# Two attentions whose turned maxima and turned outputs are copied out of PSUM by ScalarE

## The chip, the cores and the metric

One core of one Trainium2 chip runs the whole program. The metric is the device time of one launch in microseconds (us). The engines are called PE (TensorE; PEld is its loading of weights), DVE (VectorE), ACT (ScalarE), POOL (GpSimd) and SP (SyncE, which issues the DMAs here).

## The reference

Input x is 4 batches of 1024 tokens of 128 features, in fp32. Four residual blocks follow each other:

```python
x = x + attn_a(layernorm(x))     # causal, 16 heads of 8 features, rope, w_qkv, w_proj
x = x + ffn(layernorm(x))        # 8 experts, top 2, square(relu)
x = x + attn_b(layernorm(x))     # not causal, 16 heads, biases
x = x + ffn(layernorm(x))
# in both attentions:
p = softmax(q @ k.T / sqrt(8))
o = p @ v
```

## The kernel before

Each attention (`attend`, tiles aa_* for the causal one, ab_* for the other) works on one *quad* of 4 heads of one batch at a time: 4 quads for each of 4 batches, 16 in all. For a quad there are two passes over the scores. The first pass ("max") computes scores with queries on the partitions into a bank of psA (PE, L1215), and DVE reduces each bank of 128x512 to row maxima (L1146; on diagonal blocks of the causal attention L1141 adds the mask too). The maxima of a quad are negated (L1153), split in three bf16 parts by POOL, turned by PE (`turn_max`, L1223), copied out of psA by DVE (L1156), sent by SP to DRAM and back into three rows of Q (L1004, L1008), so that the second pass subtracts them inside the matmul. The second pass ("scores", L1262) goes to psB, ACT takes the exponential (L1111), and "weigh" (L1284) multiplies with the values into psO, 9 rows per head, of which the ninth is the sum. ACT copies psO to out_T (L1090); PE turns it (`turn_out`, L1230), and DVE takes the reciprocal of the sums (L1163) and scales (L1165) into out_n. Once in a batch out_n is turned (`turn_batch`, L1238, copied by DVE at L1173) and multiplied with the output weights (`project`, L1245, added to X by DVE at L1178).

All of this runs from one list of steps, made by `quad_steps`, that each engine goes through in order. A quad has 16 groups g in ab and 10 in aa. In each group PE does: weigh of the group two before, then any turn step, then about half of the group's max steps (they belong to the next quad, or the one behind it), the scores in two steps x = 0 and x = 1 of two exponentials each, and the other max steps. In most groups of ab that is two max steps, 8 score matmuls, two max steps; in this text the four are called A, B, C, D. The last two quads of an attention have fewer max steps or none, since nothing follows.

psA has three banks (`MAX_SLOTS = 3`). Every step of USES (max, turn_max, turn_out, turn_batch, project) takes the next one in turn, and PE waits for the release of the step three before. In the kernel before, DVE releases all of them, with semaphore `a_free`.

The queue of ACT in a group is: copy of psO if it is due, two exponentials, two exponentials. SP waits for the copied maxima and then issues the store and two loads.

Of the kernel before, what the change touches and what calls it, by code (L numbers as in the profile page):

```python
# [776 lines left out]

def quad_steps(causal, previous, project, ahead):

    lead = 0.38 if causal else 0.28
    groups = [(h, kbs) for h in range(2) for kbs in key_blocks(causal, h)]  # L790
    half = sum(h == 0 for h, _ in groups)
    costs = [blocks_of(causal, group)[1] for group in groups]
    units = max_units(causal)
    at = [0.0]
    for u in units:
        at.append(at[-1] + u[2] * u[5] + 60)
    at = [x / at[-1] for x in at]
    steps, done, turn_at = [], 0.0, None
    following = [(by, k, at[k] + by - 1 - lead) for by in (1, 2) for k in range(len(units))]
    following = [f for f in following if f[0] <= ahead and 0 <= f[2] < 1]  # L800
    for g in range(len(groups)):

        if g >= LATE:
            steps.append(("weigh", g - LATE, 0))
        elif previous:
            steps.append(("weigh", len(groups) + g - LATE, 1))

        if previous and g == 2:
            steps.append(("turn_out", 1, 1))
        if g == half + 2:  # L810
            steps.append(("turn_out", 0, 0))
        if project and g in (3, 4):
            steps.append(("turn_batch", g - 3))
        if project and g in (5, 6):
            steps.append(("project", g - 5))
# [24 lines left out]


class Round:


    def __init__(self, plans, base, per_round):
        self.plans, self.base, self.per_round = plans, base, per_round
        self.start = {r: sum(uses(plans[x]) for x in plans if x < r) for r in plans}

    def ready(self, b, r, use):

        return b * self.per_round + (self.base + self.start[r] + use)

    def slot(self, r, use):
        return (self.start[r] + use) % MAX_SLOTS

    def freed(self, b, r, use):

        at = self.start[r] + use
        if at >= MAX_SLOTS:
            return b * self.per_round + (self.base + at + 1 - MAX_SLOTS)  # L860
        return b * self.per_round + self.base if self.base else None


def attend(nc, outer, name, causal, X, next_norm, V, Q, K, qk_parts, stored, late_stores, loaded, w_out, bias_out,
# [11 lines left out]
    with ExitStack() as ctx:  # L876
# [6 lines left out]
        def sem(n):  # L883
# [9 lines left out]
        out_T = sb("out_T", [P, 2, CHUNK], F32)  # L893
        inverse = sb("inverse", [P, 2, CT, QUAD], F32)
        out_n = sb("out_n", [P, KB, C], F32)
# [10 lines left out]
        a_ready = sem("a_ready")  # L906
        a_free = sem("a_free")
        b_ready = sem("b_ready")
        exp_done = sem("exp_done")
# [7 lines left out]
        rows_loaded = sem("rows_loaded")  # L917
        inverted = sem("inverted")
        x_stored = sem("x_stored")
        x_loaded = sem("x_loaded")  # L920
# [10 lines left out]

        first_plan = first_steps(causal) + quad_steps(causal, False, False, 2)
        round_plans = {r: quad_steps(causal, True, r == QUADS, 2) for r in range(1, QUADS + 1)}
        last_plans = {r: quad_steps(causal, True, False, min(2, QUADS - 1 - r)) for r in range(1, QUADS)}
        last_plans[QUADS] = [("weigh", G - LATE + n, 1) for n in range(LATE)] + [
                             ("turn_out", 1, 1),
                             ("turn_batch", 0), ("turn_batch", 1), ("project", 0), ("project", 1)]
        PER_ROUND = sum(uses(x) for x in round_plans.values())
        first = Round({0: first_plan}, 0, 0)
        middle = Round(round_plans, uses(first_plan), PER_ROUND)  # L940
        end = Round(last_plans, uses(first_plan), PER_ROUND)

# [28 lines left out]
        def _(sp):  # L971
# [15 lines left out]
            def quad(rnd, b, r):  # L987
# [10 lines left out]
                for step in rnd.plans[r]:  # L998
                    use += step[0] in USES
                    if step[0] == "turn_max":  # L1000

                        sp.wait_ge(a_free, rnd.ready(b, r, use))
                        q = (r + step[1]) % QUADS
# [11 lines left out]
        def _(pool):  # L1015
# [10 lines left out]
            def split_maxima(b, r):  # L1026
# [14 lines left out]
                                   ALU.subtract).then_inc(max_step, 1)  # L1041

            copy_values(0, 0)

            def quad(rnd, b, r):
                unit = 0
                for step in rnd.plans[r]:
                    if step[0] == "scores":
                        unit += 2
# [30 lines left out]
        def _(act):  # L1080
# [3 lines left out]
            def copy_out(rnd, b, r, h, back):  # L1084
# [5 lines left out]
                act.copy(out_T[:, h, :], psO[:, :]).then_inc(out_copied, 1)  # L1090

            def quad(rnd, b, r):
                unit = 0
                if rnd is end and r == QUADS:
                    copy_out(rnd, b, r, 1, 1)
                    next_root(act, 0, 0)
                for step in rnd.plans[r]:
                    if step[0] != "scores":
                        continue
# [9 lines left out]
                    for _ in range(2):  # L1109
                        act.wait_ge(b_ready, b * (QUADS * U) + (r * U + unit + 1))  # L1110
                        act.activation(weights[:, weight_slot(b, r, unit), 0:n], psB[:, unit % SCORE_SLOTS, 0:n],  # L1111
                                       ACT.Exp, scale=SCALE).then_inc(exp_done, 1)
                        unit += 1

            rounds(act, quad)

        @block.vector
        def _(dve):
# [4 lines left out]
            def quad(rnd, b, r):  # L1123
# [3 lines left out]
                for step in rnd.plans[r]:  # L1127
                    kind = step[0]
                    if kind not in USES:
                        continue  # L1130
                    bank = psA[:, rnd.slot(r, use), :]
                    use += 1

                    dve.wait_ge(a_ready, rnd.ready(b, r, use))
                    if kind == "max":
# [15 lines left out]
                        if step[2] == len(units) - 1:  # L1151
                            dve.wait_ge(a_free, rnd.ready(b, r, use))
                            dve.tensor_reduce(neg_max[:, s, :], maxima[:, s, :, :], AX.X, ALU.max, negate=True  # L1153
                                              ).then_inc(neg_ready, 1)
                    elif kind == "turn_max":
                        dve.tensor_copy(max_rows[0:PARTS * QUAD * KB, (r + step[1]) % 2, :],  # L1156
                                        bank[0:PARTS * QUAD * KB, 0:P // 2].bitcast(BF16)).then_inc(a_free, 1)
                    elif kind == "turn_out":

                        _, h, back = step  # L1160
                        q = (r - back) % QUADS
                        y = bank.rearrange("p (t j w) -> p t j w", t=CT, j=QUAD)
                        dve.reciprocal(inverse[:, h, :, :], y[:, :, :, D]).then_inc(inverted, 1)  # L1163
                        dve.wait_ge(inverted, b * (2 * QUADS) + (2 * (r - back) + h + 1))
                        dve.tensor_tensor(  # L1165
                            out_n[:, CT * h:CT * (h + 1), q * QUAD * D:(q + 1) * QUAD * D]
                            .rearrange("p t (j d) -> p t j d", d=D),
                            y[:, :, :, 0:D], inverse[:, h, :, :].unsqueeze(3).broadcast_to([P, CT, QUAD, D]),
                            ALU.mult).then_inc(a_free, 1)
                        if rnd is end and r == QUADS:  # L1170
                            next_invert(dve, 0, 0)
                    elif kind == "turn_batch":
# [10 lines left out]
        def _(pe):  # L1183
# [3 lines left out]
            def quad(rnd, b, r):  # L1187
                use = unit = 0
                turned = {}
                for step in rnd.plans[r]:  # L1190
                    kind = step[0]
                    if kind in USES:
                        if rnd.freed(b, r, use) is not None:

                            pe.wait_ge(a_free, rnd.freed(b, r, use))
                        bank = psA[:, rnd.slot(r, use), :]
                        use += 1
# [28 lines left out]
                    elif kind == "turn_out":  # L1226
# [4 lines left out]
                        mm.then_inc(a_ready, 1)  # L1231
                        out_use = use
                    elif kind == "turn_batch":

                        if step[1] == 0:
                            pe.wait_ge(a_free, rnd.ready(b, r, out_use))
                        for u in range(CT):
# [3 lines left out]
                    elif kind == "project":  # L1241

                        pe.wait_ge(a_free, rnd.ready(b, r, turned[step[1]]))
                        for u in range(CT):
# [285 lines left out]
```

## Time and profile before

| | us |
|---|---|
| median of 3 runs | 1657.75 (1656.58 to 1658.26) |
| the profiled execution | 1654.9 |
| its span | 1653.2 |
| PE busy | 1523.0 (92%) |
| DVE busy | 1378.6 (83%) |
| ACT busy | 1130.9 (68%) |
| POOL busy | 248.0 (15%) |

The span is cut by stage: the first projection up to about 85 us, attention aa to 575, experts fa to 712, second projection pb to 783, attention ab from there to 1515, experts fb to the end. The mean granted clock of TensorE over the span is 0.954. Busy time of PE has modelled ends, so that a PE shown busy can still have waited inside a matmul's record; the distance between starts is the safer reading.

### The profile page before, as it was taken

The page shows a single profiled execution, that of the slowest core. Times are in us where ns is not written, and L with a number is a line of the kernel's source. Part 1 is how long each engine was busy: PE and PEld are TensorE (multiplying, and loading weights), DVE is VectorE, ACT ScalarE, POOL GpSimd, SP SyncE. Part 2 cuts the span into 40 slices and gives each one's busy share as a digit, 9 for nine tenths or more (in the row PEclk, how much of TensorE's full clock was granted, in tenths as well). Part 3 has the DMA queues.
Part 4 walks back from the last instruction along what each step waited for, and adds up shares of the span by engine and source line. Part 5 has one row for each costly group of instructions (what it writes and reads, how often), then busy time and mean ns, then how long its engine had stood idle before and what let it go on. Part 6 is the DMA issues. An engine that isn't in the chain of part 4 may idle for free. (4 is left out here: it accounts for less than half of the span.)

```text
span 1653.2 us, 33327 instructions
## 1 busy us (share of the span) xinstructions
PE 1523.0 (92%) x11648; PEld 640.3 (39%) x11648; DVE 1378.6 (83%) x3454; ACT 1130.9 (68%) x2232; POOL 248.0 (15%) x401
## 2 busy tenths in 40 slices
PE   5589999999999899972999999999999999998998
PEld 3323343343343367641123333333333333323766
DVE  6698988888988178882999999999999999933787
ACT  4407766767767677762068887888788877887775
POOL 5602222222212211152002000000000000001110
PEclk9759999999999999996589999999999999999999
DMA  5421111211110000046801111111111111000000
GB/s 155 147 70 31 39 53 33 60 32 56 37 48 14 2 2 1 0 65 116 161 1 32 31 31 31 31 31 31 31 31 31 31 31 31 2 3 1 14 19 20
DMA packets 100994, 65.56 MB, mean 40 GB/s; under 512 B 62744, under 2 KB 85656, under 8 KB 100848
## 3 DMA queue, kind: packets, MB, share of 16 engines
q1 hardware_dynamic: 100848, 63.66, 17.2%
q8 instruction: 85, 1.39, 0.4%
q14 instruction: 61, 0.50, 0.1%
HBM read 46.06 MB, written 17.56 MB: 38 GB/s over the span
## 5 line engine op out<-in xcount | busy, mean ns | idle before, releaser
L1146 DVE TENSOR_REDUCE ab_maxima<-ab_psA 128x1 f32<-128x512 f32 x1024 | 631.8, 683 | 7.5 <-PE ab_psA L1215 6.8
L1111 ACT ACTIVATE ab_weights<-ab_psB 128x512 f32<-128x512 f32 x1024 | 527.8, 604 | 131.7 <-PE ab_psB L1262 131.6
L1111 ACT ACTIVATE aa_weights<-aa_psB 128x512 f32<-128x512 f32 (+1 forms) x640 | 303.1, 562 | 126.8 <-PE aa_psB L1262 126.2
L1215 PE MATMUL ab_psA<-K,Q 64*128 64x512 bf16 x1024 | 271.2, 403 | 23.3 <-DVE ab_maxima L1120 20.5
L1262 PE MATMUL ab_psB<-Q,K 64*128 64x512 bf16 x2048 | 274.8, 377 | 0.6
L1284 PE MATMUL ab_psO<-ab_weights,ab_values 128*9 128x512 f32 x2048 | 267.8, 595 | 0.4 <-ACT ab_weights L1111 0.4
L1146 DVE TENSOR_REDUCE aa_maxima<-aa_psA 128x1 f32<-128x512 f32 (+2 forms) x384 | 222.9, 639 | 30.1 <-PE aa_psA L1215 29.7
L1215 PEld LDWEIGHTS ab_psA<-K,Q 64*128 64x128 bf16 x1024 | 77.4, 94 | 310.1 <-DVE ab_maxima L1146 260.8
L1215 PE MATMUL aa_psA<-K,Q 64*128 64x512 bf16 (+3 forms) x768 | 180.9, 344 | 8.2 <-DVE aa_maxima L1141 6.0
L1262 PE MATMUL aa_psB<-Q,K 64*128 64x512 bf16 (+3 forms) x1536 | 174.3, 325 | 0.2
L1284 PE MATMUL aa_psO<-aa_weights,aa_values 128*9 128x512 f32 (+3 forms) x1536 | 153.8, 487 | 15.1 <-ACT aa_weights L1111 12.0
L1141 DVE CUSTOM_DVE_ANT_0 aa_psA<-aa_psA,mask_row 128x384 f32<-128x384 f32 (+1 forms) x256 | 152.2, 653 | 3.5 <-PE aa_psA L1215 3.4
L1262 PEld LDWEIGHTS ab_psB<-Q,K 64*128 64x128 bf16 x2048 | 112.2, 94 | 95.9 <-ACT ab_weights L1111 22.3
L1058 POOL TENSOR_SCALAR_AFFINE_SELECT aa_weights<-aa_weights 128x512 f32<-128x512 f32 x128 | 79.7, 634 | 299.5 <-ACT aa_weights L1111 299.5
L1215 PEld LDWEIGHTS aa_psA<-K,Q 64*128 64x128 bf16 x768 | 59.8, 96 | 113.2 <-DVE aa_maxima L1141 49.7
L1262 PEld LDWEIGHTS aa_psB<-Q,K 64*128 64x128 bf16 x1536 | 83.2, 94 | 44.7 <-ACT aa_weights L1111 10.8
L672 DVE SCALAR_TENSOR_TENSOR X<-fb_psY,fb_weight,X 128x128 f32 (+1 forms) x256 | 72.1, 345 | 20.3 <-PE fb_psY L706 18.8
L672 DVE SCALAR_TENSOR_TENSOR X<-fa_psY,fa_weight,X 128x128 f32 (+1 forms) x256 | 72.0, 344 | 20.2 <-PE fa_psY L706 18.9
L706 PEld LDWEIGHTS fa_psY<-w_sb,fa_hidden 128*128 128x128 f32 x512 | 65.6, 191 | 38.0 <-DVE X L672 16.1
L706 PEld LDWEIGHTS fb_psY<-w_sb,fb_hidden 128*128 128x128 f32 x512 | 65.7, 191 | 37.6 <-DVE X L672 16.1
L1032 POOL CAST ab_max_parts<-ab_neg_max 128x32 bf16<-128x32 f32 x16 | 3.4, 210 | 480.9 <-DVE ab_neg_max L1153 480.9
L706 PE MATMUL fa_psY<-w_sb,fa_hidden 128*128 128x128 f32 x512 | 69.0, 278 | 2.9 <-ACT fa_hidden L584 2.9
(153 smaller groups left out, 1457.8 us busy)
## 6 DMA issues: line engine op xcount, KB each, us to landing
Q<-q_parts_b SPq DMA_DIRECT2D x288, 32.0 KB
K<-k_parts_b SPq DMA_DIRECT2D x288, 32.0 KB
Q<-q_parts_a SPq DMA_DIRECT2D x64, 96.0 KB
K<-k_parts_a SPq DMA_DIRECT2D x64, 96.0 KB
q_parts_a<-qk_split SPq DMA_DIRECT2D x24, 128.0 KB, 2.5
k_parts_a<-qk_split SPq DMA_DIRECT2D x24, 128.0 KB, 2.4
q_parts_b<-qk_split SPq DMA_DIRECT2D x24, 128.0 KB, 2.8
k_parts_b<-qk_split SPq DMA_DIRECT2D x24, 128.0 KB, 3.2
```

The costliest lines, as they stand in the source:

```text
L672: dve.scalar_tensor_tensor(x, psY[:, e % YS, flat(u)], weight[:, k % 2, u, e:e + 1], x, ALU.mult, ALU.add).then_inc(added, 1)
L706: mm = pe.matmul(psY[:, n % YS, flat(u)], hidden[:, n % HS, flat(u)], W["w2"][:, n % E, :], start=True, stop=True)
L1032: pool.tensor_copy(max_parts[:, s, 0, :], neg_max[:, s, :]).then_inc(max_step, 1)
L1058: pool.affine_select(out=w, in_=w, pattern=[[0, QUAD], [1, P]], compare_op=ALU.is_ge, fill=0.0, base=0, channel_multiplier=-1).then_inc(ma ...
L1111: act.activation(weights[:, weight_slot(b, r, unit), 0:n], psB[:, unit % SCORE_SLOTS, 0:n], ACT.Exp, scale=SCALE).then_inc(exp_done, 1)
L1141: dve.tensor_tensor_reduce(bank[:, 0:n], bank[:, 0:n], mask_row[:, CHUNK - n:CHUNK], 1.0, NEG, ALU.add, ALU.max, maxima[:, s, j * KB + qt, ...
L1146: dve.tensor_reduce(maxima[:, s].rearrange("p (j t) h -> p j t h", t=KB)[:, j:j + pairs, qt, half:half + 1], bank[:, 0:pairs * n].rearrang ...
L1215: mm = pe.matmul(bank[:, xx * n:(xx + 1) * n], span(Q[q], 0, e, x + xx, P * qt, P), span(K[q], 0, e, x + xx, CHUNK * half, n), start=xx == ...
L1262: mm = pe.matmul(psB[:, (unit + e) % SCORE_SLOTS, at:at + CHUNK - n0], span(K[q], n, e, x, P * kb, P), span(Q[q], n, e, x, CHUNK * h + n0, ...
L1284: mm = pe.matmul(psO[32 * j:32 * j + VW, n0:CHUNK], values[:, (r - back) % 2, QUAD * kb + j if causal else KB * j + kb, :], weights[:, uni ...
```

## The change

`turn_max` and `turn_out` banks are now read by ACT (`BY_SCALAR`). ACT copies the turned maxima to max_rows, and the turned outputs, unscaled and with their sums, to a new tile out_y. The copy stands in ACT's queue behind the two exponentials of the first scores step that follows the turn step; only in the first quad's `turn_max` and in the last round of the attention is it done at its own place. ACT releases these banks with a new semaphore `a_copied`, on which PE and SP now wait. DVE takes reciprocals for half a batch (all 16 heads of 512 tokens) at once from out_y, and POOL multiplies (`normalise`). `turn_batch` and `project` stand three groups later, at groups 6 and 7, and 8 and 9. The list of steps has otherwise the same order.

```diff
-def quad_steps(causal, previous, project, ahead):
+def quad_steps(causal, previous, project, ahead, last=False):
...
+        if last and g == half + 4:
+            steps.append(("normalise", 0))
+        if project and g == 4:
+            steps.append(("normalise", 1))
+        if project and g in (6, 7):
+            steps.append(("turn_batch", g - 6))
+        if project and g in (8, 9):
+            steps.append(("project", g - 8))
...
+BY_SCALAR = ("turn_max", "turn_out")
...
+            def normalise(rnd, b, r, h):
+                pool.wait_ge(inverted, 2 * b + h + 1)
+                if b:
+                    pool.wait_ge(a_ready, turned_ready[b - 1])
+                pool.tensor_tensor(
+                    out_n[:, CT * h:CT * (h + 1), :].rearrange("p t (j d) -> p t j d", d=D),
+                    out_y[:, CT * h:CT * (h + 1), :, 0:D],
+                    inverse[:, CT * h:CT * (h + 1), :].unsqueeze(3).broadcast_to([P, CT, HEADS, D]),
+                    ALU.mult).then_inc(normalised, 1)
...
+            def copy_turned(rnd, b, r, step, use):
+                bank = psA[:, rnd.slot(b, r, use - 1), :]
+                act.wait_ge(a_ready, rnd.ready(b, r, use))
+                if step[0] == "turn_max":
+                    act.copy(max_rows[0:PARTS * QUAD * KB, (r + step[1]) % 2, :],
+                            bank[0:PARTS * QUAD * KB, 0:P // 2].bitcast(BF16)).then_inc(a_copied, 1)
+                else:
...
+                    act.copy(out_y[:, CT * h:CT * (h + 1), QUAD * q:QUAD * (q + 1), :],
+                             bank.rearrange("p (t j w) -> p t j w", t=CT, j=QUAD)[:, :, :, 0:VW]
+                             ).then_inc(a_copied, 1)
...
                 for step in rnd.plans[r]:
+                    use += step[0] in USES
+                    if step[0] in BY_SCALAR:
+                        if rnd is end and r == QUADS or rnd is first and step == ("turn_max", 0):
+                            copy_turned(rnd, b, r, step, use)
+                        else:
+                            turned.append((step, use))
                     if step[0] != "scores":
                         continue
...
                         act.activation(weights[:, weight_slot(b, r, unit), 0:n], psB[:, unit % SCORE_SLOTS, 0:n],
                                        ACT.Exp, scale=SCALE).then_inc(exp_done, 1)
                         unit += 1
+                    while turned:
+                        copy_turned(rnd, b, r, *turned.pop(0))
...
-                        if rnd.freed(b, r, use) is not None:
-                            pe.wait_ge(a_free, rnd.freed(b, r, use))
+                        at = rnd.ready(b, r, use)
+                        if at >= MAX_SLOTS and order[at - MAX_SLOTS] in BY_SCALAR:
+                            pe.wait_ge(a_copied, rnd.by_scalar(b, r, use + 1 - MAX_SLOTS))
+                        elif at >= MAX_SLOTS:
+                            pe.wait_ge(a_free, rnd.by_vector(b, r, use + 1 - MAX_SLOTS))
```

## Rows read from the trace of the kernel before

**Rows 1.** Busy time by stretch, twelve quads of ab; columns named in the header.
```profile
core 0: us, PE busy (x) PEld busy (x) DVE busy (x) ACT busy (x) POOL busy (x), PEclk, DMA share, GB/s
868.00:1382.00 514.00, 512.71 (x4021) 167.60 (x4020) 496.45 (x853) 406.22 (x793) 23.95 (x67) 1.00 0.16 30
```

**Rows 2.** Timeline, PE, an ordinary group of ab: start us, us, work, count [idle before].
```profile
1024.93 1.05 PE L1284 MATMUL ab_psO<-ab_weights,ab_values 128*9 128x512 f32 x8
1025.91 0.39 PE L1215 MATMUL ab_psA<-K,Q 64*128 64x512 bf16 x2
...
1027.00 0.47 PE L1215 MATMUL ab_psA<-K,Q 64*128 64x512 bf16 x2
1027.40 1.05 PE L1284 MATMUL ab_psO<-ab_weights,ab_values 128*9 128x512 f32 x8
```

**Rows 3.** Timeline, PE, a group of ab with a turned output.
```profile
1030.85 0.66 PE L1230 MATMUL ab_psA<-ident,ab_out_T 128*128 128x128 f32 x4
1031.43 0.39 PE L1215 MATMUL ab_psA<-K,Q 64*128 64x512 bf16 x2
...
1032.52 0.64 PE L1215 MATMUL ab_psA<-K,Q 64*128 64x512 bf16 x2
1033.10 1.05 PE L1284 MATMUL ab_psO<-ab_weights,ab_values 128*9 128x512 f32 x8
```

**Rows 4.** Timeline, DVE, the same group.
```profile
1031.54 0.26 DVE L1163 RECIPROCAL ab_inverse<-ab_psA 128x16 f32<-128x16 f32 x1 [0.25 <-PE ab_psA L1230]
1031.83 0.29 DVE L1165 TENSOR_TENSOR ab_out_n<-ab_psA,ab_inverse 128x128 f32<-128x128 f32 x1
1032.04 2.48 DVE L1146 TENSOR_REDUCE ab_maxima<-ab_psA 128x1 f32<-128x512 f32 x4
```

**Rows 5.** Timeline, ACT, same group: all four exponentials, and the third alone.
```profile
1032.35 2.07 ACT L1111 ACTIVATE ab_weights<-ab_psB 128x512 f32<-128x512 f32 x4 [0.99 <-PE ab_psB L1262]
```
```profile
1033.32 0.60 ACT L1111 ACTIVATE ab_weights<-ab_psB 128x512 f32<-128x512 f32 x1
```

**Rows 6.** Timeline, ab group with turned maxima: PE's next weigh, ACT's third exponential.
```profile
1041.08 1.05 PE L1284 MATMUL ab_psO<-ab_weights,ab_values 128*9 128x512 f32 x8
```
```profile
1041.37 0.60 ACT L1111 ACTIVATE ab_weights<-ab_psB 128x512 f32<-128x512 f32 x1
```

**Rows 7.** Timeline, aa group with the first half's output: next weigh, third exponential.
```profile
305.82 0.62 PE L1284 MATMUL aa_psO<-aa_weights,aa_values 128*9 128x512 f32 x4
```
```profile
305.98 0.60 ACT L1111 ACTIVATE aa_weights<-aa_psB 128x512 f32<-128x512 f32 x1
```

**Rows 8.** Timeline, aa group with turned maxima: PE, then ACT's third exponential.
```profile
311.30 0.63 PE L1215 MATMUL aa_psA<-K,Q 64*128 64x384 bf16 x3
311.86 1.05 PE L1284 MATMUL aa_psO<-aa_weights,aa_values 128*9 128x384 f32 x16
...
315.14 1.03 PE L1262 MATMUL aa_psB<-Q,K 64*128 64x512 bf16 x8
```
```profile
312.25 0.61 ACT L1111 ACTIVATE aa_weights<-aa_psB 128x512 f32<-128x512 f32 x1
```

**Rows 9.** Timeline, SP, the maxima of that group: store, then two loads.
```profile
310.46 0.31 SPq L1004 DMA_DIRECT2D max_rows_dram<-aa_max_rows  x1
311.88 0.55 SPq L1008 DMA_DIRECT2D Q<-max_rows_dram  x2
```

**Rows 10.** Groups by line and form, ACT: count | busy us, mean ns | idle.
```profile
L1111 ACT ACTIVATE aa_weights<-aa_psB 128x256 f32<-128x256 f32 x128 | 38.8, 390 | 13.2 <-PE aa_psB L1262 13.2
```

**Rows 11.** Timeline, the end of ab: ACT, then PE.
```profile
1508.99 0.58 ACT L1090 COPY ab_out_T<-ab_psO 128x512 f32<-128x512 f32 x1 [1.17 <-PE ab_psO L1284]
...
1510.88 0.20 ACT L119 ACTIVATE std<-std 128x4 f32<-128x4 f32 x1
```
```profile
1509.72 0.63 PE L1230 MATMUL ab_psA<-ident,ab_out_T 128*128 128x128 f32 x4 [0.80 <-ACT ab_out_T L1090]
```

**Rows 12.** Groups by line and form, POOL, whole span.
```profile
L134 POOL TENSOR_TENSOR xn<-X,mv 128x512 f32<-128x512 f32 x32 | 36.8, 1150 | 228.4 <-DVE mv L112 228.2 <-issue 0.2
```

**Rows 13.** Groups by line and form, 838 to 1467 us, where ab has max steps.
```profile
L1165 DVE TENSOR_TENSOR ab_out_n<-ab_psA,ab_inverse 128x128 f32<-128x128 f32 x29 | 8.4, 291 | 1.0
```

More of the change, by code:

```diff
@@ L893, in attend @@
         out_T = sb("out_T", [P, 2, CHUNK], F32)
-        inverse = sb("inverse", [P, 2, CT, QUAD], F32)
+        inverse = sb("inverse", [P, KB, HEADS], F32)
+        out_y = sb("out_y", [P, KB, HEADS, VW], F32)
         out_n = sb("out_n", [P, KB, C], F32)
@@ L932, in attend @@
         first_plan = first_steps(causal) + quad_steps(causal, False, False, 2)
-        round_plans = {r: quad_steps(causal, True, r == QUADS, 2) for r in range(1, QUADS + 1)}
-        last_plans = {r: quad_steps(causal, True, False, min(2, QUADS - 1 - r)) for r in range(1, QUADS)}
+        round_plans = {r: quad_steps(causal, True, r == QUADS, 2, r == QUADS - 1) for r in range(1, QUADS + 1)}
+        last_plans = {r: quad_steps(causal, True, False, min(2, QUADS - 1 - r), r == QUADS - 1) for r in range(1, QUADS)}
         last_plans[QUADS] = [("weigh", G - LATE + n, 1) for n in range(LATE)] + [
-                             ("turn_out", 1, 1),
+                             ("turn_out", 1, 1), ("normalise", 1),
                              ("turn_batch", 0), ("turn_batch", 1), ("project", 0), ("project", 1)]
         PER_ROUND = sum(uses(x) for x in round_plans.values())
-        first = Round({0: first_plan}, 0, 0)
-        middle = Round(round_plans, uses(first_plan), PER_ROUND)
-        end = Round(last_plans, uses(first_plan), PER_ROUND)
+        order = [s[0] for plans in [{0: first_plan}] + [round_plans] * (BATCH - 1) + [last_plans]
+                 for r in sorted(plans) for s in plans[r] if s[0] in USES]
+        first = Round({0: first_plan}, 0, 0, order)
+        middle = Round(round_plans, uses(first_plan), PER_ROUND, order)
+        end = Round(last_plans, uses(first_plan), PER_ROUND, order)
+        outs = [n for n, kind in enumerate(k for k in order if k in BY_SCALAR) if kind == "turn_out"]
+        out_at = [outs[2 * QUADS * b + 2 * (QUADS - 1) + h] + 1 for b in range(BATCH) for h in range(2)]
+        turned_ready = [middle.ready(b, QUADS, 0) + 1 + max(
+            n for n, step in enumerate(s for s in round_plans[QUADS] if s[0] in USES) if step[0] == "turn_batch")
+            for b in range(BATCH - 1)]
         def rounds(engine, quad):
@@ L1047, in quad @@
                 for step in rnd.plans[r]:
+                    if step[0] == "normalise":
+                        normalise(rnd, b, r, step[1])
                     if step[0] == "scores":
@@ L1090, in copy_out @@
                 act.copy(out_T[:, h, :], psO[:, :]).then_inc(out_copied, 1)
+            def copy_turned(rnd, b, r, step, use):
[5 more added lines that the diff above has]
+                else:
+                    _, h, back = step
+                    q, batch = (r - back) % QUADS, b + (r - back) // QUADS
+                    if q == 0 and batch:
+                        act.wait_ge(normalised, 2 * (batch - 1) + h + 1)
+                    act.copy(out_y[:, CT * h:CT * (h + 1), QUAD * q:QUAD * (q + 1), :],
+                             bank.rearrange("p (t j w) -> p t j w", t=CT, j=QUAD)[:, :, :, 0:VW]
+                             ).then_inc(a_copied, 1)
             def quad(rnd, b, r):
-                unit = 0
+                unit = use = 0
+                turned = []
                 if rnd is end and r == QUADS:
@@ L1128, in quad @@
                     kind = step[0]
+                    if kind == "normalise":
+                        h = step[1]
+                        dve.wait_ge(a_copied, out_at[2 * b + h])
+                        dve.reciprocal(inverse[:, CT * h:CT * (h + 1), :], out_y[:, CT * h:CT * (h + 1), :, D]
+                                       ).then_inc(inverted, 1)
+                        if rnd is end and r == QUADS:
+                            next_invert(dve, 0, 0)
                     if kind not in USES:
                         continue
-                    bank = psA[:, rnd.slot(r, use), :]
+                    bank = psA[:, rnd.slot(b, r, use), :]
                     use += 1
+                    if kind in BY_SCALAR:
+                        continue
                     dve.wait_ge(a_ready, rnd.ready(b, r, use))
@@ L1151, in quad @@
                         if step[2] == len(units) - 1:
-                            dve.wait_ge(a_free, rnd.ready(b, r, use))
+                            dve.wait_ge(a_free, rnd.by_vector(b, r, use))
                             dve.tensor_reduce(neg_max[:, s, :], maxima[:, s, :, :], AX.X, ALU.max, negate=True
                                               ).then_inc(neg_ready, 1)
[L1155 to L1171, printed above, removed]
                     elif kind == "turn_batch":
@@ L1241, in quad @@
                     elif kind == "project":
-                        pe.wait_ge(a_free, rnd.ready(b, r, turned[step[1]]))
+                        pe.wait_ge(a_free, rnd.by_vector(b, r, turned[step[1]]))
                         for u in range(CT):
```

33 lines of the change are left out of this document (17 added, 16 removed).

## The prediction

> **What bounds the kernel now.** I read the busy time by stretch first, then the timeline of single groups in the middle of each attention, one engine at a time. In twelve quads of ab, PE is shown busy for 512.7 of 514 us, DVE for 496.5 and ACT for 406.2, at a granted clock of 1.00 [rows 1]. Neither PE nor DVE can be called the bound from shares alone, so I looked at what starts what. An ordinary group of ab lasts 1027.40 - 1024.93 = 2.47 us from weigh to weigh [rows 2]. PE starts A and B at 1025.91, right behind weigh, and D ends the group: D takes the bank that A had, so it needs DVE to be through with A. Weigh, A, the reduction of A, D, weigh: a loop through both engines and through the three banks of psA, with little air in it. In it a bank is given back by DVE about 0.7 us after it is begun. What counts for this change is therefore not only how much DVE has to do, but when each bank of psA comes back.
>
> In a group with a turned output, PE does four transposes at 1030.85, then A and B at 1031.43, the scores, C and D from 1032.52, and the next weigh at 1033.10 [rows 3]. DVE begins the reciprocal at 1031.54, scales at 1031.83 and starts on A at 1032.04 [rows 4]. ACT, idle for 0.99 us, starts the four exponentials of the group at 1032.35, because only then the first scores are there; the third starts at 1033.32 [rows 5].
>
> **The bank of a turn step, by the change.** Banks go round by three. The turn step takes one, A the second, B the third, and C the one of the turn step. Before, DVE has scaled out of it by 1031.83 + 0.29 = 1032.12, ahead of C's start at 1032.52 [rows 3, 4]. After, ACT gives it back, and its copy stands behind the two exponentials of x = 0. Two exponentials run ahead of it, so the copy takes the place of the third, at 1033.32 [rows 5]: already 0.8 us after C wants the bank. PE works in order: behind C stand D and the weigh of the next group, so the whole kernel waits. Of PE's loop nothing can make this up, since the group after it starts from that weigh.
>
> The price of the copy: no row shows it. It reads 144 elements per partition (turned output) or 128 (maxima) out of PSUM. ACT takes 0.20 us for 4 elements [rows 11] and 0.39 for 256 [rows 10], 0.60 for 512 [rows 5]. On that line it is 0.39 - 112 x 0.21/256 = 0.30, and nearer to 0.28 for 128; I take 0.29 and 0.28, with ends 0.20 and 0.39 us. From the end of an ACT copy to the start of a PE that waits for it there are 1509.72 - (1508.99 + 0.58) = 0.15 us [rows 11]. From D to weigh it takes 0.32 (D starts about 0.08 after C: 1027.40 - 1027.08) [rows 2]; when the wait ends, C and D can both go at once.
>
> - *Turned output in ab.* 1033.32 + 0.29 + 0.15 + 0.32 = 1034.08 for the next weigh, against 1033.10 [rows 3, 5]: +0.98 us.
> - *Turned maxima in ab.* 1041.37 + 0.28 + 0.15 + 0.32 = 1042.12, against 1041.08 [rows 6]: +1.04 us.
> - *Turned output of the first half in aa* (group 5, two max steps ahead of the scores). 305.98 + 0.29 + 0.15 + 0.32 = 306.74, against 305.82 [rows 7]: +0.92 us. DVE gets C later by as much, so its own backlog on the diagonal blocks moves along with it.
> - *Turned maxima in aa* (group 7). 312.25 + 0.28 + 0.15 = 312.68 for the max step that starts at 311.30 before; from there to weigh 0.56 before, of which some 0.08 is a wait that goes: 313.16 against 311.86 [rows 8]: +1.30 us.
> - *Turned output of the second half in aa* (group 2). Only one max step is on either side of the scores, so the third step behind it comes in the next group, after a weigh of about 1 us. The copy is done by then: 0.
>
> How often: the stall needs three more steps in psA right behind the turn step, which is so wherever max steps are still in the plan. In ab 29 turned outputs lie in that stretch [rows 13], and by the plan 14 turned maxima (not the first, which ACT copies at once, and not the last, which has no max steps behind it). In aa it is 15 outputs of the first half and 14 maxima.
>
> 29 x 0.98 + 14 x 1.04 + 15 x 0.92 + 14 x 1.30 = 28.4 + 14.6 + 13.8 + 18.2 = 75.0 us.
>
> **What is removed from DVE.** In the group of rows 4, reciprocal and scaling take 1032.04 - 1031.54 = 0.50 us. With them gone, A starts when PE has it: 1031.43 + 0.39 + 0.04 = 1031.86, that is 0.18 earlier [rows 3, 4]. But C stands still until 1033.76, and by then DVE has done A and B and waits. So none of it reaches the weigh: it is worth nothing here, and 0.18 us each if the stall were not there.
>
> **The other edits.** *Reciprocal by half batch* on DVE, 8 in an attention, about 0.26 us each [rows 4], while DVE has just gained 4 times as much: 0. *The product on POOL*: 512 elements, 1.15 us [rows 12], on an engine that is busy 24 of 514 us [rows 1]. It is asked for at group 4 and needed at groups 6 and 7, at least two groups or 4.9 us later: hidden. Behind it in POOL's queue are the masks of aa, wanted only after that group's exponentials: 0. *Moved turn_batch and project*: same steps, same cost, in other groups; between -0.5 and +0.5 us for each of the 3 batches of an attention that this touches, I take 0. *SP*: its queue holds only the store and loads of the maxima, and the loads of the next quad, which are issued earlier in the round. In aa the store goes from 310.46 to 312.25 + 0.28 = 312.53, 2.1 us later. The loads are issued 1.42 us behind it and, if they take as long again, the rows are there 3.1 us after the store, at 315.7; the scores that need them stand at 315.14 before and at 316.44 after the stall [rows 8, 9]. So 0.7 us is left: 0, and if the loads take 0.7 longer than that, up to 14 x 0.7 = 10 us. *ACT's own load*: 48 copies of 0.3 us in an attention, in an engine with 108 us idle of 514 [rows 1]: 0 beyond the wait above; in the last two quads, up to 2 us.
>
> *The end of each attention.* ACT's copy comes behind the load of the root's table and the root itself, which end at 1510.88 + 0.20 = 1511.08 [rows 11]. Copy to 1511.4, reciprocal to 1511.7, product on POOL to 1512.9 [rows 12], and only then the second half can be turned; the first half no longer has to wait. PE then has the projection of both halves in front of it, about 2 us with nothing to overlap the second. Against the present order that is +0.5 to +1.4; I take 0.75 for each attention, 1.5 in all.
>
> **Sum.** 75.0 + 1.5 = 76.5 us. The profiled execution took 1654.9 us (span 1653.2), which gives 1731.4. The median of the runs is 2.85 above it, so I forecast 1657.75 + 76.5 = 1734 us.
>
> **Rivals.**
>
> *The bank comes back in time, and DVE's relief counts* (faster). For it speaks that DVE is shown busy for 97% of ab [rows 1] and starts A 0.18 us late in each such group. Gain: 0.18 x (29 + 15) = 7.9, less 1.5 at the ends: -6.4, so 1651 us. It decides only if the copy is over by 1032.52 less 0.15, which is when the first exponential starts (1032.35) [rows 3, 5]; the copy stands behind two of them. A step between the queues that I misread would be needed.
>
> The Trainium skill has a rule that would give this side even more: the page Perfetto Trace Analysis, section Identifying the Most-Contended Engine, says to take the Vector engine's occupancy as the measure and to relieve the busiest engine first. By it all 64 x (0.26 + 0.29) = 35 us of DVE work would come off, 1623 us. The trace agrees that DVE is nearly full, but PE is too [rows 1].
>
> *Half of the stall is covered.* If DVE still had banks in reserve while C waits, or the groups after it ran faster than 2.47 us until the time is made up, half of the price would come back: 38 us, 1696. Against it: A's reduction starts from PE's own end in the next group as in every group [rows 2], so no group can run ahead.
>
> *The rows of maxima come late in aa.* Adds up to 10 us to the forecast: 1744. It decides from 0.7 us on.
>
> *Nothing changes.* Gains and losses would have to be of one size; I see no mechanism that makes them so.
>
> **Chances and range.** The stall as priced, with or without late rows, 0.84; half covered 0.06; the bank in time 0.07; near nothing 0.03. The unknown prices: a copy of 0.20 or 0.39 instead of 0.29 moves 72 groups by -6 or +7 us; a wake-up of half the 0.15, by -5; late rows +10; the last quads +2. That is 1734 - 11 = 1723 to 1734 + 19 = 1753. Since the half-covered case lies below, I widen the low end to 1706. A measurement of this kernel can tell about 0.2%, 3.3 us, from no change: faster 0.07, within 0.2% 0.02, slower 0.91.
>
> **What would show it.** In ab a group with a turned output should last about 4.2 us from weigh to weigh instead of 3.23, with PE standing about 1.1 us ahead of C and named as waiting for ACT's copy of out_y; likewise 3.9 instead of 2.87 for turned maxima. DVE should be idle for close to 1 us in the same groups, about 70 times, and its busy share should fall. ACT's copies should be near 0.29 us. Ordinary groups should stay at 2.47. In aa the group with the first half's output and the one with the maxima should be longer, the one with the second half's output not. The experts should not move. I would be wrong if ACT's copy ran ahead of the exponentials, if the wait of C ended elsewhere, or if the longer stand of PE brought its granted clock below the 1.00 of rows 1.

## The result, and the profile after

The changed kernel takes 1727.82 us (median of 4 runs, 1721.94 to 1730.38) against 1658.01 for the kernel before, measured beside it: a ratio of 1.0413, with a 95% interval of 1.038 to 1.0445. The forecast was 1734. The profiled execution took 1726.29 us, its span is 1724.5 where it was 1653.2: 71.3 us more.

Busy time of the engines, from the page of the kernel after:

```profile
PE 1533.4 (89%) x11648; PEld 642.1 (37%) x11648; DVE 1356.4 (79%) x3310; ACT 1147.9 (67%) x2328; POOL 265.1 (15%) x417
```

DVE has 22 us less to do, ACT and POOL 17 more each, and no engine's share of the span went up. The time did not go into work but into waiting. A stretch of twelve quads of ab, which answers to [rows 1], by the view of busy time by stretch:

```profile
899.00:1413.00 514.00, 482.47 (x3791) 154.35 (x3783) 461.58 (x752) 390.16 (x784) 25.15 (x65) 1.00 0.16 29
```

PE went from 512.7 to 482.5 us of 514 and DVE from 496.5 to 461.6, at the same clock of 1.00. Who waited for whom, on PE (us in all, times, longest), from the view of waits of the kernel after:

```profile
PE ab_psA L1273 <- ACT ab_out_y L1141: 28.2, 29, 1.0
PE aa_psA L1273 <- ACT aa_out_y L1141: 14.6, 15, 1.0
PE aa_psA L1273 <- ACT aa_max_rows L1133: 13.3, 14, 1.0
PE ab_psA L1273 <- ACT ab_max_rows L1133: 10.4, 14, 0.7
```

These are four new waits, with the counts 29, 15, 14 and 14 of the forecast and 66.5 us between them. The turned output of the second half in aa has none, and its group stayed at 3.11 us, as forecast. One of them, as PE, DVE and ACT have it in their timelines (kernel after, a group of ab with a turned output, beside [rows 3 to 5]):

```profile
1091.01 1.05 PE L1343 MATMUL ab_psO<-ab_weights,ab_values 128*9 128x512 f32 x8
1091.99 0.66 PE L1288 MATMUL ab_psA<-ident,ab_out_T 128*128 128x128 f32 x4
1092.58 0.39 PE L1273 MATMUL ab_psA<-K,Q 64*128 64x512 bf16 x2
1092.80 1.03 PE L1321 MATMUL ab_psB<-Q,K 64*128 64x512 bf16 x8
1094.80 0.39 PE L1273 MATMUL ab_psA<-K,Q 64*128 64x512 bf16 x2 [0.97 <-ACT ab_out_y L1141]
1095.12 1.05 PE L1343 MATMUL ab_psO<-ab_weights,ab_values 128*9 128x512 f32 x8
```
```profile
1093.00 1.29 DVE L1217 TENSOR_REDUCE ab_maxima<-ab_psA 128x1 f32<-128x512 f32 x2 [0.57 <-PE ab_psA L1273]
1095.23 1.29 DVE L1217 TENSOR_REDUCE ab_maxima<-ab_psA 128x1 f32<-128x512 f32 x2 [0.94 <-PE ab_psA L1273]
```
```profile
1093.49 1.08 ACT L1171 ACTIVATE ab_weights<-ab_psB 128x512 f32<-128x512 f32 x2 [0.99 <-PE ab_psB L1321]
1094.46 0.28 ACT L1141 COPY ab_out_y<-ab_psA 128x144 f32<-128x144 f32 x1
1094.62 1.12 ACT L1171 ACTIVATE ab_weights<-ab_psB 128x512 f32<-128x512 f32 x2
```

ACT stands idle for 0.99 us, in most of which the turned output is ready, then does two exponentials, then the copy from 1094.46 to 1094.74; C and D start together at 1094.80. DVE, which was to be relieved, is through with A and B at 1094.29 and waits. The group lasts 1095.12 - 1091.01 = 4.11 us, where it was 3.23. The group of aa with the turned maxima, beside [rows 8] (timeline of PE, kernel after):

```profile
348.82 0.26 PE L1281 MATMUL aa_psA<-ident_bf,aa_max_parts 128*96 128x128 bf16 x1
...
351.81 0.55 PE L1273 MATMUL aa_psA<-K,Q 64*128 64x384 bf16 x3 [0.95 <-ACT aa_max_rows L1133]
352.29 1.05 PE L1343 MATMUL aa_psO<-aa_weights,aa_values 128*9 128x384 f32 x16
...
354.03 0.62 PE L1343 MATMUL aa_psO<-aa_weights,aa_values 128*9 128x512 f32 x4
```

What the new work costs by itself, from the groups by line and form (count | busy us, mean ns | idle before):

```profile
L1141 ACT COPY ab_out_y<-ab_psA 128x144 f32<-128x144 f32 x32 | 9.1, 284 | 0.0
L1133 ACT COPY ab_max_rows<-ab_psA 96x128 bf16<-96x128 bf16 x16 | 4.2, 261 | 44.3 <-PE ab_psA L1281 44.3
...
L1194 DVE RECIPROCAL ab_inverse<-ab_out_y 128x64 f32<-128x64 f32 x8 | 4.4, 546 | 47.0 <-ACT ab_out_y L1141 47.0
L1071 POOL TENSOR_TENSOR ab_out_n<-ab_out_y,ab_inverse 128x512 f32<-128x512 f32 x8 | 8.6, 1075 | 114.0 <-DVE ab_inverse L1194 114.0
```

Where the 71.3 us are, by the first and last weigh of each attention ("first and last start"; kernel before, then after):

```profile
L1284 PE MATMUL aa_psO<-aa_weights,aa_values x1536: 271/540/598, 125.5 to 567.7; 128*9 128x512 f32 x96, 128*9 128x384 f32 x32, 128*9 128x128 f32 x32, 128*9 128x256 f32 x32
L1284 PE MATMUL ab_psO<-ab_weights,ab_values x2048: 589/593/599, 838.8 to 1508.3; 128*9 128x512 f32 x187
```
```profile
L1343 PE MATMUL aa_psO<-aa_weights,aa_values x1536: 271/540/1061, 126.4 to 590.5; 128*9 128x512 f32 x96, 128*9 128x384 f32 x32, 128*9 128x128 f32 x32, 128*9 128x256 f32 x32
L1343 PE MATMUL ab_psO<-ab_weights,ab_values x2048: 589/593/598, 866.1 to 1574.6; 128*9 128x512 f32 x187
```

Inside aa that is 464.1 - 442.2 = 21.9 us, inside ab 708.5 - 669.5 = 39.0, and 10.4 lie outside: at the two ends, in the second projection and at the start of the experts.

The end of ab, which answers to [rows 11] (timeline of PE, kernel after):

```profile
1576.00 0.63 PE L1288 MATMUL ab_psA<-ident,ab_out_T 128*128 128x128 f32 x4 [0.80 <-ACT ab_out_T L1126]
1576.46 0.60 PE L1297 MATMUL ab_psA<-ident,ab_out_n 128*128 128x128 f32 x4
1579.42 1.09 PE L1297 MATMUL ab_psA<-ident,ab_out_n 128*128 128x128 f32 x4 [2.36 <-POOL ab_out_n L1071]
1580.30 3.08 PE L1304 MATMUL ab_psA<-wb,ab_out_nT 128*128 128x128 f32 x16
```

PE waits 2.36 us for POOL's product. Busy time by stretch from the last weigh of ab towards the first output of the experts, kernel before and kernel after (that output starts at 1521.22 before and at 1592.72 after, so the second stretch ends 0.3 us short of it):

```profile
1508.30:1521.20 12.90, 8.87 (x54) 5.42 (x46) 5.97 (x30) 5.75 (x9) 1.04 (x1) 1.00 0.00 0
```
```profile
1574.60:1592.40 17.80, 12.78 (x54) 8.45 (x46) 7.31 (x38) 6.03 (x10) 3.31 (x4) 0.73 0.00 0
```

Up to that output it took 5.2 us longer. The two stretches hold as many instructions of PE, and the granted clock was 0.73 instead of 1.00, so part of the time it stood at the lower of its two levels (1.2 instead of 2.4 GHz).

### The profile page after: what moved, and what is told of

Read it like the earlier page. It is cut to its first block and busy times, and to the rows that moved or that the text cites. A ratio compares the mean times of both kernels' runs of the same rounds, so it can differ in the third digit from the quotient of the medians.

```text
span 1724.5 us, 33327 instructions
## 1 busy us (share of the span) xinstructions
PE 1533.4 (89%) x11648; PEld 642.1 (37%) x11648; DVE 1356.4 (79%) x3310; ACT 1147.9 (67%) x2328; POOL 265.1 (15%) x417
## 5 line engine op out<-in xcount | busy, mean ns | idle before, releaser
L1171 ACT ACTIVATE ab_weights<-ab_psB 128x512 f32<-128x512 f32 x1024 | 533.9, 605 | 163.0 <-PE ab_psB L1321 163.0
L1171 ACT ACTIVATE aa_weights<-aa_psB 128x512 f32<-128x512 f32 (+1 forms) x640 | 309.2, 562 | 142.3 <-PE aa_psB L1321 141.8
L1273 PE MATMUL ab_psA<-K,Q 64*128 64x512 bf16 x1024 | 262.4, 404 | 60.5 <-ACT ab_out_y L1141 28.2
L1273 PE MATMUL aa_psA<-K,Q 64*128 64x512 bf16 (+3 forms) x768 | 176.9, 346 | 37.4 <-ACT aa_out_y L1141 14.6
L1273 PEld LDWEIGHTS ab_psA<-K,Q 64*128 64x128 bf16 x1024 | 73.5, 94 | 353.7 <-DVE ab_maxima L1217 250.5
```

Source lines behind the costliest of these rows:

```text
L1273: mm = pe.matmul(bank[:, xx * n:(xx + 1) * n], span(Q[q], 0, e, x + xx, P * qt, P), span(K[q], 0, e, x + xx, CHUNK * half, n), start=xx == ...
```

## The experiments

The theory under test: the time goes where a bank of psA comes back later than PE wants it again, and it comes back late because of the copy's place in ACT's queue. The rivals: the copies cost what they cost on ACT wherever they stand; a release by another engine is slow in itself; GpSimd's product or the later steps cost it.

**Copies at their own place.** ACT copies when the turn step comes in its list, ahead of the group's exponentials.

```diff
-                        if rnd is end and r == QUADS or rnd is first and step == ("turn_max", 0):
+                        if True:
                             copy_turned(rnd, b, r, step, use)
```

> ACT copies every turned bank at the turn step's own place in its queue, ahead of the group's exponentials; nothing else differs from the changed kernel. Bank theory: the whole stall goes. A group of ab with a turned output falls from 4.11 to 3.05 us (3.23 in the kernel before), one with turned maxima from 3.79 to 2.87; DVE's relief now counts 0.18 us in 44 groups, and only the later ends of the attentions stay, so 1650 to 1658 us. Rival, the load: the same 96 copies on the same engine cost what they cost wherever they stand, or the release by another engine is what is slow: above 1700 us, groups at 4.1 us as now.

1652.07 us, 0.9967 of the kernel before (0.9955 to 0.998). The same instructions as in the changed kernel, in another order on one engine, are 76 us faster. Timelines of PE and ACT of this kernel, a group of ab with a turned output:

```profile
1046.56 1.05 PE L1343 MATMUL ab_psO<-ab_weights,ab_values 128*9 128x512 f32 x8
...
1049.22 0.47 PE L1273 MATMUL ab_psA<-K,Q 64*128 64x512 bf16 x2
1049.61 0.62 PE L1343 MATMUL ab_psO<-ab_weights,ab_values 128*9 128x512 f32 x4
```
```profile
1048.23 0.28 ACT L1141 COPY ab_out_y<-ab_psA 128x144 f32<-128x144 f32 x1 [0.18 <-PE ab_psA L1288]
1049.04 1.08 ACT L1171 ACTIVATE ab_weights<-ab_psB 128x512 f32<-128x512 f32 x2 [0.53 <-PE ab_psB L1321]
```

The copy now fills part of the 0.99 us in which ACT stood idle, and delays no exponential. The group lasts 3.05 us, as expected; all 29 of ab do, within 0.01. With the bank in time, DVE's relief is worth its 0.18 us: the reduction of A starts 0.42 us after A itself (1048.55 - 1048.13 in this trace), where it was 0.61 (1032.04 - 1031.43, [rows 3, 4]).

**Copies behind four exponentials.** Later instead of earlier.

```diff
-                    while turned:
+                    while turned and x == 1:
                         copy_turned(rnd, b, r, *turned.pop(0))
```

> The copies stand behind all four exponentials of the group instead of behind the first two. Bank theory: each of the 72 stalls grows by two exponentials, 2 x 0.48 = 0.95 us: +68 us against the changed kernel, about 1795 us; groups of ab with a turned output at 5.07 us, with turned maxima at 4.75. Rival, the load: the same 1727 us, since the work is the same.

1875.42 us in one run, 148 above the changed kernel where 68 were expected. The groups are where the theory had them: 5.09 us with a turned output in ab, 4.76 with turned maxima, which makes 72 x 0.98 = 70 us in both attentions. The other 77 or so were not expected, and came through the clock. Beside the profile of the changed kernel, 56 of the 72 stalled groups ran at the full clock throughout and are 54.7 us longer in all, 0.98 each; everything beyond 0.98 us a stall lies in the 92 of 412 groups in which the granted clock stood at 0.50 for a part. Timeline of PE, with the busy time of a stretch in it (its PEclk stands third from the end):

```profile
1106.55 1.03 PE L1321 MATMUL ab_psB<-Q,K 64*128 64x512 bf16 x8
1109.53 0.61 PE L1273 MATMUL ab_psA<-K,Q 64*128 64x512 bf16 x2 [1.95 <-ACT ab_out_y L1141]
1110.07 1.90 PE L1343 MATMUL ab_psO<-ab_weights,ab_values 128*9 128x512 f32 x8
...
1113.78 1.04 PE L1343 MATMUL ab_psO<-ab_weights,ab_values 128*9 128x512 f32 x8
```
```profile
1109.50:1112.90 3.40, 3.37 (x16) 0.67 (x18) 1.65 (x3) 0.00 (x0) 0.00 (x0) 0.50 0.00 0
```

After PE has stood for 1.95 us, the clock granted is 0.50; the weigh takes 1.90 us instead of 1.05, and the one after it 1.04 again. The clock fell 51 times in the two attentions, which have 72 stalls of this kind: most of them bring it about, not all. With the changed kernel's stalls of 0.97 us the clock stayed at 1.00 through both attentions' inner quads.

**Behind one exponential.** The dose between.

```diff
                         unit += 1
-                    while turned:
-                        copy_turned(rnd, b, r, *turned.pop(0))
+                        while turned:
+                            copy_turned(rnd, b, r, *turned.pop(0))
```

> The changed kernel with each turned bank copied behind the first exponential of the group instead of behind the first two. The fourth dose beside 0, 2 and 4 exponentials ahead of the copy. Bank theory: one exponential less is 0.48 us less in each stall, so a group of ab with a turned output lasts 4.11 - 0.48 = 3.63 us and one with turned maxima 3.31; 72 stalls x 0.48 = 35 us less than the changed kernel, about 1693 us. Rival, a stall of fixed size per release by ACT: 1727 as now.

1692.64 us in one run, groups of 3.62 and 3.31 us. The four doses side by side (start to start of weigh, ab):

| exponentials ahead of the copy | group with turned output, us | group with turned maxima, us | the kernel, us |
|---|---|---|---|
| 0 | 3.05 | 2.87 | 1652 |
| 1 | 3.62 | 3.31 | 1693 |
| 2 (the change) | 4.11 | 3.79 | 1728 |
| 4 | 5.09 | 4.76 | 1875 |

From one on, each exponential adds 0.49 us, which is the distance of two exponentials in ACT's queue. A fixed price per release by ACT is out.

**One kind at its own place, the other as in the change.**

```diff
-                        if rnd is end and r == QUADS or rnd is first and step == ("turn_max", 0):
+                        if rnd is end and r == QUADS or rnd is first and step == ("turn_max", 0) or step[0] == "turn_out":
```

> Turned outputs are copied at their own place, turned maxima behind two exponentials as in the changed kernel. Bank theory: 28 stalls of maxima stay, 14 x 0.92 in ab and 14 x 1.22 in aa = 30 us above the run with all copies at their own place, so about 1683 us. Rival, the moved scaling on GpSimd costs the time: 1727 us less at most a few.

1681.07 us in one run: 29.0 above the run with both at their own place. The other way round (`"turn_max"` in that condition):

> Turned maxima are copied at their own place, turned outputs behind two exponentials as in the changed kernel. Bank theory: the 44 stalls of outputs stay, measured against a group without the stall at 3.05 us: 29 x 1.06 + 15 x 1.0 = 46 us above the run with all copies at their own place, so about 1699 us; the two halves of the price add up to the whole. Rival, the maxima are the culprit because their rows reach the scores late: 1655 us.

1701.64 us in one run: 49.6 above it. The two parts sum to 78.6, and the whole is 1727.82 - 1652.07 = 75.8: they add up within the spread of single runs. Rows of maxima that came late would have left most of the time with the maxima; they have the smaller part, and their stall is the same kind of wait.

**The copies on DVE.** `BY_SCALAR = ()`, and DVE gets the two copies, unscaled; half-batch reciprocals, POOL's product and the later steps stay.

```diff
+                    elif kind == "turn_out":
+                        _, h, back = step
...
+                        dve.tensor_copy(out_y[:, CT * h:CT * (h + 1), QUAD * q:QUAD * (q + 1), :],
+                                        bank.rearrange("p (t j w) -> p t j w", t=CT, j=QUAD)[:, :, :, 0:VW]
+                                        ).then_inc(a_free, 1)
```

> The changed kernel with both copies given back to DVE (unscaled, at the steps' own places); reciprocals by half a batch, GpSimd's product and the later turn_batch and project stay. Bank theory: what matters is when the bank comes back, not who gives it. DVE's copy of 144 elements takes about 0.3 us where reciprocal and scaling took 0.5, so it is through with the bank before PE's A is there, and a group of ab with a turned output lasts 3.05 to 3.10 us: 1650 to 1658 us, like the run with ACT's copies at their own place. Rival, the relief of DVE by ACT is what gains in that run: 1658 us or more here, groups at 3.2.

1650.23 us, 0.9961 of before (0.9947 to 0.9975). The group with a turned output is 3.05 us here too. So the gain of the first experiment does not need ACT: taking the scaling out of the bank is enough. DVE is busy for 1373.7 us here, 24 more than with ACT's copies (1349.8), and the kernel is no slower; whether the shorter hold of the bank or DVE's shorter work inside the group makes the gain, the run does not tell apart, since the copy shortens both. It also clears GpSimd's product and the moved steps of the 70 us.

**The turn step behind A and B, in the changed kernel.** Its bank is then wanted by the next group's A instead of by C; ACT's queue is untouched.

```diff
-        if g == half + 2:
-            steps.append(("turn_out", 0, 0))
+        behind_max = []
...
+        if g == half + 2:
+            behind_max.append(("turn_out", 0, 0))
...
-        steps += now[:len(now) // 2]
+        steps += now[:len(now) // 2] + behind_max
```

> The changed kernel, its copies behind two exponentials as they are, but with the turn steps behind the group's first max steps. The bank of the turn step is then wanted three steps later by the next group's A (in ab), 1.4 us after C. Bank theory: ab loses its stalls altogether with ACT's queue unchanged, groups with a turned output at about 3.0 us; in aa the group with the maxima keeps about 1 us of stall, since its last max step is the third one. About 1665 us. Rival, the copy's place in ACT's queue costs by itself, through later exponentials: 1727 as now.

1677.69 us in one run, 13 above what I expected. In ab no group waits for ACT any more, with the copy behind the same two exponentials: 50 us went by moving not the copy but the need for its bank. In aa the group with the turned maxima kept a wait for ACT (14 times, up to 0.7 us) and lasts 4.31 us. The 3.0 us that I expected for a group with a turned output is 3.25. Why shows in the same edit on the kernel before:

> The kernel before with one edit: the turn steps stand behind the group's first max steps instead of ahead of them, all on DVE as before. Bank theory in a general form (what waits behind the turn step decides, not DVE's load): DVE has A and B to reduce while PE turns, so the group of ab with a turned output falls from 3.23 to about 3.0 us with the same work on DVE: 29 x 0.2 + 15 x 0.15 = 8 us less than before, about 1650. Rival, DVE's work is what bounds these groups: 3.2 us as before, 1658.

1662.03 us, 1.0029 of before (1.0018 to 1.004): slower, where I had expected 8 us less. The group with a turned output is 3.25 us, the same as with ACT's deferred copy, and the one with turned maxima 3.07 where it was 2.87. Timelines of PE and DVE of this kernel:

```profile
1034.63 0.39 PE L1216 MATMUL ab_psA<-K,Q 64*128 64x512 bf16 x2
1035.13 0.66 PE L1231 MATMUL ab_psA<-ident,ab_out_T 128*128 128x128 f32 x4
1035.72 1.04 PE L1263 MATMUL ab_psB<-Q,K 64*128 64x512 bf16 x8
```
```profile
1034.39 0.68 DVE L1147 TENSOR_REDUCE ab_maxima<-ab_psA 128x1 f32<-128x512 f32 x1
```

The scores follow A and B by 0.23 us in an ordinary group; here the turn starts 0.50 us after A. It needs the bank of the previous group's D. That is the reduction shown; it ends at 1035.07, and the turn starts at 1035.13. I had looked at who wants the turn's bank and not at whose bank the turn wants: with three banks, every step has both neighbours.

**The ends.** ACT copies the last turned output ahead of the root's table load, and DVE does the last product of the attention.

```diff
                     copy_out(rnd, b, r, 1, 1)
-                    next_root(act, 0, 0)
...
                             copy_turned(rnd, b, r, step, use)
+                            if rnd is end and r == QUADS:
+                                next_root(act, 0, 0)
...
+                            dve.wait_ge(inverted, 2 * b + h + 1)
+                            dve.tensor_tensor(
...
+                                ALU.mult).then_inc(end_normalised, 1)
```

With the copies at their own place:

> ACT's copies at their own place, as in the first experiment, and at the end of each attention ACT copies the last turned output ahead of the root's table load, and DVE does the last product instead of GpSimd. PE's idle stretch ahead of the last turn falls from 2.4 to about 1.5 us. If the ends cost what the changed kernel's trace shows (2.2 and 2.4 us until the experts start, and 2.4 more where the clock falls), this gives back 2 to 6 us on 1652: 1646 to 1650. Rival, the ends hide behind the start of the experts: 1652.

1647.62 us, 0.9937 of before (0.9918 to 0.9956): the fastest kernel here by its median, faster than both that this study began with. From the last weigh to the first transposition of the experts it takes 7.62 us in both attentions, where it was 7.5 before and 9.7 and 10.0 after the change. PE's wait for the last product is 1.3 us instead of 2.4.

On the changed kernel, with all its stalls:

> The changed kernel with only its ends altered: ACT copies the last turned output ahead of the root's table load, DVE does the last product. All 72 stalls stay. Bank theory: 1719 to 1726 us, as the ends were 9.7 and 10.0 us from the last weigh to the experts and come down to about 7.6 each, with up to 2 us more where the clock stays up. Rival, the stalls are caused by GpSimd's product in some way: much nearer to 1658.

1721.49 us, 1.0394 of before (1.0377 to 1.041): 6 us off the changed kernel's median. The ranges of the two overlap (1718.99 to 1724.91 and 1721.94 to 1730.38), so the size of that gain is loose; that the stalls are not GpSimd's is plain. And with DVE's copies:

> Both copies on DVE at their own place, unscaled, and the last product of each attention on DVE, too, instead of GpSimd. It joins the two best so far. The groups stay at 3.05 us; from the last weigh to the first transposition of the experts 8.07 us become about 7.6, twice, and less time is lost to the halved clock where it fell: 1645 to 1650 us. Against it: the clock's fall at the end of each attention does not depend on this, and the result is the 1650 of the run without it.

1650.27 us, 0.9956 of before (0.9941 to 0.9971), no less than without the edit (1650.23). The two gave the same time although the ends of this profiled run were 7.64 and 9.07 us against 8.08 twice. So differences of up to 4 us between the four kernels without stalls (1647.6, 1650.2, 1650.3 and 1652.1) are not settled by these runs; that each of them beats the kernel before, by 0.3 to 0.6%, is.

## Why the prediction was right

**The mechanism** was the one forecast, at its place and with its counts: 29 + 14 + 15 + 14 stalls, and the wait named is that for ACT's copies. The direction held; 1728 lies 6 us under the forecast and inside its range. That it came so near is partly luck, since two misses had opposite signs: in the profiles the two attentions grew by 60.9 us and not 75.0, and what lies outside them by 10.4 and not 1.5.

**What it was built from, term by term.**

- *The bank, held by two exponentials*: right. The third exponential's old place is where the copy stands, 1094.46 being 0.97 after the first.
- *The price of the copy*, taken from a line between other ACT rows: 0.29 and 0.28 us, measured 0.284 and 0.261.
- *The wake-up of 0.15 us* (from the end of ACT's copy to the start of the waiting PE), taken from a row at the end of ab: mis-sized. From the end of the copy to C it is 1094.80 - 1094.74 = 0.06. In the row that I used PE also started on another kind of work; my lower end had it at half of 0.15, and it was less. It is most of why a turned output cost 4.11 - 3.23 = 0.88 us and not 0.98, and turned maxima in ab 0.92 and not 1.04. It was 0.06 (0.055) in all 72 stalls, and 72 x 0.09 = 6.5 us.
- *ab*: 43.0 forecast, 39.0 measured.
- *aa*: 32.0 forecast, 21.9 measured. The two stalls of a quad are 0.82 and 1.23 us instead of 0.92 and 1.30, but I also took it that nothing makes them up. The group behind the maxima does, in part: from 352.29 to 354.03 it lasts 1.74 us, and it lasted 313.94 - 311.86 = 2.08 before. My reading is that DVE's backlog held PE there before, and that DVE worked it off during the stall; no run isolates this. And the moved steps seem to have paid a little: an ordinary quad grew by 1.67 us, but a batch's last quad and the next one together from 59.0 to 61.9, which is 0.4 less than twice that.
- *The ends, 1.5 us for both*: the step that failed. Until the experts' first transposition they cost 2.2 and 2.5 us, since the reciprocal over 64 columns took 0.55 us where I had put 0.26 (the price of the one over 16), and since I gave nothing for the clock. At the end of ab the granted clock fell, the projection's 16 products took 3.08 us instead of 2.02, and the start of the experts, of which I had said that it should not move, another 2.8 us. In aa, where the clock fell at this place before the change too, the way from the last weigh to the experts' first output grew by only 1.7 us in all. With PE's wait of 2.36 us the clock fell in 11 of the 12 ends that the profiled runs hold; with a wait of 0.77 to 1.8 us (the kernel before, DVE's copies, the altered ends and others) in 7 of 14. So the fall goes with the long wait more often, and the wait is neither enough for it nor needed. The rest of the 10.4 us, in the two projections and the experts, no run assigns.

**Of the rivals**, the bank in time was not what the change did, but it was priced at 1651 us on the condition that the copy is over before C, and the kernel that meets this condition took 1652. The Trainium skill's page Perfetto Trace Analysis, section Identifying the Most-Contended Engine, measures the Vector engine by its occupancy and would have the engine with the highest optimised first. Here DVE's busy time fell by 29 us with the bank in time, for a gain of 6, and by 22 with the bank late, for a loss of 70. The same page, in its section Optimization Strategy, looks for the semaphore that ends a gap, and names a gap that repeats on the engine that should be full as a possible sign of too few buffers. The trace has such a gap, with 0.57 and 0.94 us of idle time on DVE in the group shown; that a fourth bank would close it is not shown, as every run here has three.

The half-covered stall did not happen in ab; in aa some 0.3 of 2.05 us per quad did come back. The late rows of maxima did not show: no wait of PE's matmuls names them, and one wait of its weight loads does, of 0.4 us.

## What to carry to other kernels

Before a step is given to a less busy engine, write down what stands ahead of it in that engine's queue and which buffer it holds meanwhile: the price is that delay less the slack of the next user of the buffer, times the number of steps, however cheap the step is and however idle the engine. In a ring of three banks look both ways, at who wants this bank next and at whose bank this step takes. An engine's relief counts only once nothing else holds the loop, and then only as far as the next wait. The rule priced stalls of up to 0.97 us; at 1.95 us the fall of the clock cost as much again.

## What the runs showed of the hardware

Waits of one and of two microseconds are not alike for PE. Stalls of about 1 us in every quad left the granted clock at 1.00 in both attentions' inner quads; those of 1.95 us made it fall to 0.50 again and again, and there the eight matmuls of a weigh took 1.90 us instead of 1.05. Doubling the length of the stall from two to four exponentials cost 148 us where the stalls alone account for 70. The same at the ends: after a wait of 2.36 us the clock fell, and 16 products took 3.08 us instead of 2.02. This came in 11 of 12 such ends, and in 7 of 14 with a shorter wait.

An ACT release reached a waiting PE in 0.06 us. A DVE reciprocal over 64 columns read from SBUF in strides took 546 ns, against 258 over 16 columns out of PSUM.
